# Passing the turned rows of quarters 0 and 1 to the shared expert through DRAM

## What was changed

At the end of quarter 0 and of quarter 1, ScalarE sends the whole turned quarter, with the two columns ahead of it, from `ln2T` to `lt_d`; the next quarter's first copy into `ln2T` waits for that store. SyncE loads `lt_d[0]` back into `ln2T` behind the last up projection of quarter 2, and `lt_d[1]` into `lnT` behind that of quarter 3. `turn_shared`, both `land_shared`, their eight loads of `l2r` and their places in the list are gone.

```diff
@@ stages()
-            if e in (1, 4) and ic > 0:
-                out.append(("ts", (0 if e == 1 else 4) + ic - 1))
-            if e in (2, 5) and ic == 0:
-                out.append(("ts", 3 if e == 2 else 7))
@@ DRAM
+    lt_d = dram("lt_d", [2, 128, CC, 514], BF16, "Internal")
@@ TensorE: gate()
                     elif ic == 0:
-                        t.wait_ge(s_sc, MS(f"s:halo{4 * q}"))
-                        for g in range(4 * q, 4 * q + 4):
-                            turned(t, "ts", g)
+                        t.wait_ge(s_ltl[q], 16)
@@ TensorE
-            def turn_shared(g):
-                m = l2r_no[("ts", g)]
-                t.wait_ge(s_l2r[m % 2], 16 * (m // 2 + 1))
-                b = turn_bank("ts", g)
-                for kc in range(CC):
-                    mm = t.transpose(pt[b][:, kc, :], l2r[m % 2][:, 128 * kc:128 * (kc + 1)], EYE)
-                PE(mm, f"ts{g}")
@@ VectorE
-            def land_shared(g):
...
-                DV(v.tensor_copy(lns(q)[:, :, 16 + 128 * i:144 + 128 * i], pt[1]), f"xts{g}")
@@ ScalarE: land2()
+                if i == 0 and 1 <= c <= 2:
+                    s_.wait_ge(s_lts[c - 1], 16)
...
                 SC(s_.activation(l2dst(g)[:, :, 16 + 128 * i:144 + 128 * i], pt[1], AF.Copy), f"l2t{g}")
+                if i == 3 and c < 2:
+                    s_.wait_ge(s_sc, SC.v)
+                    s_.dma_start(lt_d[c], ln2T[:, :, 14:528]).then_inc(s_lts[c], 16)
@@ ScalarE
-            def land_shared(g):
...
-                    SC(s_.activation(lns(q)[:, :, 16 + 128 * i:144 + 128 * i], pt[0], AF.Copy), f"xts{g}")
@@ SyncE: ld_l2r()
-                    what0, g0 = l2rs[m - 2]
-                    if what0 == "sd":
-                        sy.wait_ge(s_dv, MS(f"v:so{g0}"))
-                    else:
-                        sy.wait_ge(s_pe, MS(f"t:ts{g0}"))
+                sy.wait_ge(s_dv, MS(f"v:so{l2rs[m - 2][1]}"))
@@ SyncE: the list
-                if what in ("sd", "ts") and l2r_no[(what, a)] + 2 < len(l2rs):
+                if what == "sd" and l2r_no[(what, a)] + 2 < len(l2rs):
                     ld_l2r(l2r_no[(what, a)] + 2)
-                elif what == "idx":
+                if what == "u" and a in ((("S", 2), ICC - 1), (("S", 3), ICC - 1)):
+                    q = a[0][1] - 2
+                    sy.wait_ge(s_pe, MS(f"t:u{gn[a]}"))
+                    sy.wait_ge(s_lts[q], 16)
+                    sy.dma_start(lns(q)[:, :, 14:528], lt_d[q]).then_inc(s_ltl[q], 16)
+                if what == "idx":
```

More of the change, by code:

```diff
@@ L248, in build_one @@
                 turn_no[("T", a * NTT + j)] = len(turn_no)
-        if what == "ts":
-            turn_no[("ts", a)] = len(turn_no)
-        if what in ("ts", "sd"):
+        if what == "sd":
             l2r_no[(what, a)] = len(l2r_no)
@@ L270, in build_one @@
         s_l2s = [sem(f"s_l2s{i}") for i in range(2)]
+        s_lts = [sem(f"s_lts{i}") for i in range(2)]
+        s_ltl = [sem(f"s_ltl{i}") for i in range(2)]
         s_cw = [sem(f"s_cw{i}") for i in range(ICC)]
@@ L607, in _ @@
                     turn_rows(a)
-                elif what == "ts":
-                    turn_shared(a)
                 elif what == "dn":
@@ L885, in _ @@
                     land_rows(a)
-                elif what == "ts":
-                    land_shared(a)
                 elif what == "dn":
```

## The program it belongs to

```python
# x: (8, 2048, 1024) f32; one layer
x = x + W_output(sigmoid(r) * wkv(w, u, k, v))    # k, v, r: mixes of layernorm(x) and its shift by one token
h = layernorm(x)                                  # (8, 2048, 1024)
# router: softmax over 16, top 2; column 15 is the identity, 0..14 are experts (1024 -> 512 -> 1024)
routed = combine[:, 15:16] * h
for e in range(15):
    routed += combine[:, e:e+1] * (silu(h @ gate_w[e]) * (h @ up_w[e]) @ down_w[e])
# shared expert: causal convolution of 3 taps over time as gate (1024 -> 512)
gate = conv1d(h, conv_w, padding=[(2, 0)])
x = x + routed + silu(gate) * (h @ shared_up_w) @ shared_down_w
```

## Baseline

| what | value |
|---|---|
| time, median of 3 | 890.23 us (887.59 to 890.48) |
| the profiled execution, its own time | 888.94 us |
| its span, slowest core | 887.5 us (all cores 872.0 to 887.5) |
| TensorE busy | 679.2 us (77%) |
| VectorE / ScalarE / GpSimd busy | 419.4 / 325.7 / 204.3 us |
| GpSimd's DMA queue | 19744 packets, 88.85 MB, 60.8% of 16 engines' span |
| SyncE's and ScalarE's DMA queue | 12272 packets, 41.09 MB, 15.7% |
| a weight load from GpSimd, issue to landing | 26.7 us (1024 KB written) |

### Profiler output for the unedited kernel

One profiled execution on the slowest core, in us unless ns is written; L12 is line 12 of the kernel. 1 busy time (PEld: TensorE's weight loads), 2 busy tenths in 40 slices (PEclk: granted clock), 3 DMA queues, 4 the chain that ended last, 5 costly groups with the idle time before them and its releaser, 6 DMA issues.

```text
span 887.5 us, 12186 instructions; the slowest of 8 cores (872.0 to 887.5 us)
## 1 busy us (share of the span) xinstructions
PE 679.2 (77%) x3848; PEld 343.8 (39%) x3848; DVE 419.4 (47%) x714; ACT 325.7 (37%) x586; POOL 204.3 (23%) x250
## 2 busy tenths in 40 slices
PE   1586698877888985789658799769964799998391
PEld 1232243433433432344234455445532455554140
DVE  4979969976997883315515222221212122222130
ACT  4383385677554474671011222212201022221020
POOL 1000000000006023303131424421513064432132
PEclk9999799988898996999859799969987799999796
DMA  8779387656549937812798898999899979999873
GB/s 175 146 157 173 49 167 151 169 94 154 109 91 202 170 75 136 151 42 67 154 182 221 188 195 151 170 222 210 143 202 188 206 129 160 166 185 176 163 133 64
DMA packets 34392, 135.00 MB, mean 152 GB/s; under 512 B 7278, under 2 KB 7406, under 8 KB 27024
## 3 DMA queue, kind: packets, MB, share of 16 engines
q0 software_dynamic: 19744, 88.85, 60.8%
q1 hardware_dynamic: 12272, 41.09, 15.7%
q10 hardware_dynamic: 2304, 4.20, 1.3%
HBM read 164.42 MB, written 45.95 MB: 237 GB/s over the span
## 4 chain that ended last, share of the span: by engine, by line
PE 40%; DVE 19%; DMA 16%; ACT 12%; issue 10%; POOL 1%; ACTq 1%; DVEq 0%; SPq 0%; POOLq 0%
PE ps L566 9%; DMA out<-ysb,idxS 8%; PE ps L473 7%; PE ps L482 6%; PE ps L502 6%; DVE EV L679 3%; DMA l2r<-ln_d 3%; PE ps L395 3%; DVE mix L648 3%; DVE PQ L673 3%; DMA out<-ysb 3%; DVE mix L644 3%; PE ps L526 2%; PE ps L499 2%; DVE PQ L671 2%
## 5 line engine op out<-in xcount | busy, mean ns | idle before, releaser
L395 PE MATMUL ps<-mix,wqkv 128*128 128x512 bf16 x768 | 189.6, 405 | 38.1 <-DVE mix L648 23.1
L395 PEld LDWEIGHTS ps<-mix,wqkv 128*128 128x128 bf16 x768 | 77.1, 103 | 140.6 <-issue 66.8
L566 PE MATMUL ps<-wt,hE 128*128 128x512 bf16 (+1 forms) x360 | 95.5, 404 | 10.1 <-ACT ysb L1014 6.8
L986 ACT ACTIVATE sg<-ps 128x320 f32<-128x320 f32 (+1 forms) x76 | 35.3, 469 | 173.7 <-PE ps L482 101.5
L1147 POOL DMA_INDIRECT out<-ysb,idxS x45 | 69.6, 1548 | 111.5 <-DMA out<-ysb 29.6
L482 PE MATMUL ps<-xgT,wt 128*128 128x320 bf16 x480 | 77.7, 306 | 6.7 <-ACT sg L986 5.7
L811 DVE TENSOR_SCALAR ysb<-ps,tabS 128x512 f32<-128x512 f32 (+1 forms) x45 | 33.7, 748 | 102.7 <-PE ps L566 52.0
L502 PE MATMUL ps<-xgT,wt 128*128 128x320 bf16 x480 | 77.0, 304 | 0.0
L427 PE MATMUL ps<-wo_sb,yT 128*128 128x512 bf16 x256 | 64.7, 403 | 13.3 <-DVE x1r L688 13.1
L1128 POOL DMA_INDIRECT xg<-ln_d,idxS x45 | 45.7, 1016 | 116.8 <-PE ps L547 106.7
L770 DVE TENSOR_TENSOR hE<-sg,ps 128x320 bf16<-128x320 f32 x60 | 29.0, 486 | 82.1 <-PE ps L502 76.0
(11 more groups left out here) (158 smaller groups left out, 928.6 us busy)
## 6 DMA issues: line engine op xcount, KB each, us to landing
wt<-ew POOLq DMA_DIRECT2D x36, 1024.0 KB, 26.7
wb_d<-ew POOLq DMA_DIRECT2D x9, 1024.0 KB, 11.2
wt<-wb_d SPq DMA_DIRECT2D x9, 1024.0 KB, 15.0
xr<-x SPq DMA_DIRECT2D x15, 512.0 KB, 6.9
wqkv<-wqkv POOLq DMA_DIRECT2D x8, 768.0 KB, 8.5
l2r<-ln_d SPq DMA_DIRECT2D x24, 256.0 KB
x1r<-x SPq DMA_DIRECT2D x11, 512.0 KB, 8.8
out<-x1r SPq DMA_DIRECT2D x9, 512.0 KB, 6.2
```

The source lines that it names most:

```text
L395: mm = t.matmul(ps[:, bank, :], wqkv[:, d, b, kc, :], mix[s % 2][:, b, kc, :], start=(kc == 0), stop=(kc == CC - 1))
L566: mm = t.matmul(ps[0:w, 4 + h, :], hE[:, kc, o:o + w], w_dn(e)[:, kc, 512 * h:512 * (h + 1)], start=(kc == 0), stop=(kc == ICC - 1))
L986: SC(s_.activation(sg[n % 2][:, 0:w], ps[:, 2 * (n % 2), 0:w], AF.Silu), f"si{n}")
```

## Timing with the edit

Run time went up by 1.2%.

The changed kernel took 899.99 us (median of 10 runs, 896.34 to 909.05) against 890.53 us for the kernel before (885.20 to 898.55): ratio 1.0125, 95% interval 1.0078 to 1.0171. It is slower. Ratios leave out the slow executions, in which cores show a lower granted clock and the time is longer, and medians in us do not.

What follows compares the result with a forecast made beforehand. The prediction took TensorE and the DMA engines as both near full in the expert stage. It summed 890.2 - 24 (removed from TensorE's path) + 2 (second reload) + 11 (given back) = 879 us, range 864 to 892.

Steps and rivals of the forecast that it cites:

- two 1 MB stores in attention, off the path: In attention, the two added stores of 1 MB each were taken to be off the path and charged no time.
- 3.4 us a MB: DMA cost taken from the hardware queue, 15.7% of 887.5 us for 41.09 MB; about 7 us leave the expert stage.
- The 24 us removed: In the expert stage, TensorE loses 18.1 us idle waiting for reloaded rows and 5.7 us of turning matmuls, about 24 us.
- The 2 us for the second reload: The second 1 MB load starts about when the first rows are gathered for the experts; 2 us was charged for that.
- The 11 us given back: In experts with shared-expert additions, an earlier TensorE meets the same queue of weights and accumulations; 11 of the 24 us return.

## Afterwards

### Why the prediction was wrong

It forecast 879 us, faster; 899.99 us was measured. Its sum was: 24 us of TensorE's path removed, 2 us added by the load that brings the second stored quarter back, 11 us given back, and the two stores in attention at nothing.

**The step that failed: "two 1 MB stores in attention, off the path".** They are on it. ScalarE must not overwrite `ln2T` before quarter 1's store has read it, so it waits for the landing, and its order puts attention's exponentials and the second norm behind that wait. It waited 9.6 to 21.1 us on cores 0 to 3 and attention's last matmul began 16.0 us later (median). This is the main cause of the slowdown, whose ratio was 1.0125. It is shown from both sides: with quarters 2 and 3 landing in swapped buffers, the same stores and no such wait, attention's last matmul began at 330.9 us against 329.8 before, and the kernel took 0.9966 of the time before, by the two ratios 1.6% or 14 us less than the changed one; with the stores and their waits alone put into the kernel before, attention's part grew by 7.6 us and the time by 1.0% (ratio 1.0101). There the store landed sooner than in the changed kernel, after 21.2 to 28.1 us in place of 24.7 to 36.1; why is open.

**Why the store took so long.** The prediction took 3.4 us a MB from the mean of SyncE's queue. The store's rows are 514 columns, 1028 bytes, laid end to end, so nearly all start and end at odd places in DRAM, and cost 9.0 us a MB (6.2 to 13.4 on single cores). With 512 columns and as many packets they cost 2.6 us, the store landed in at most 16.9 us in place of 24.7 to 36.1 on cores 0 to 3, and the kernel took 0.9949 of the time before; that kernel leaves out the two columns ahead of each quarter, which the convolution needs. With whole rows of 528 columns, which leave out nothing, the stores landed in at most 11.6 us and the ratio was 0.9985 (0.9946 to 1.0024). The Trainium skill, "DMA: Bandwidth & Descriptors", section "How a descriptor splits into AXI transactions", says that a transfer is cut into pieces of 256 bytes, with a leftover, and that one that starts off a 256-byte boundary begins at the boundary below and pays for the bytes between, which are fetched and not used. By its rule a run of 1028 bytes needs, as an estimate, 33 beats of 32 bytes aligned and at most 40 unaligned, against 32 for 1024 bytes: up to 1.25 times. The direction agrees with the runs. The size does not, 9.0 against 2.6 us a MB being 3.4 times. The loads of the same rows cost little: the queue that holds them took 134.7 us with the buffers swapped and 138.7 in the changed kernel against 131.8 with 512 columns, hardly more than the cores of one run differ, and the first of the two landed in 5.6 to 8.1 us against 5.6 to 6.7. So the penalty is mainly the store's. Whether its odd length, its odd start in DRAM or its start in SBUF, which moved too, costs so much was not shown.

**The 24 us removed.** TensorE's wait for the rows loaded again in the experts and the turning left, as forecast: 18.1 + 5.7 us on the slowest core before (the wait 14.1 to 18.2 us on cores 0 to 3), neither in the changed kernel.

**The 2 us for the second reload were mis-sized.** The stretch from the last attention matmul to the first expert matmul grew by 5.8 us; with the reload moved behind expert 1 (and rows of 528 columns) the stretch was 119.8 us, as before (120.1), against 123.7 with those rows and the early reload. The ratio stayed at 0.9985, so the megabyte may be paid in the experts instead, whose part was 3.9 us longer; that is not shown, as single cores differ by more.

**The 11 us given back were more.** The expert part became 6.9 us shorter, 8.7 with the swapped buffers, so 15 to 17 of the 24 came back. The mechanism is the one foreseen: accumulations into the output land late, after 13.0 to 32.7 us on the chain that ended last, where the DMA share is 0.82 to 1.04. The place is not: it was expected at experts 7 and 13, where results of the shared expert are added, and it came earlier too, from expert 2 on. Five result buffers fill, and between 470 and 660 us ScalarE waits 25.0 to 31.6 us in all for them on cores 0 to 3, against 1.8 to 11.5 before. TensorE's wait for the gate activations behind them rose from between 7.5 and 8.5 us to between 14.6 and 23.3.

With these sizes and without the attention wait, 890.2 - 24 + 6 + 16 = 888 us, ratio 0.998; the runs with that wait removed or under 2 us gave 0.9949 to 0.9987. The 16 is what the experts' part left over, so this sum is bookkeeping and no test. With the wait's 16 us the sum is 904, where 899.99 was measured.

### What to carry to other kernels

A store from a buffer that is reused is a wait for whoever refills it: find the next writer, and count what else stands behind it in that engine's order, above all where DMA engines are full. Lay rows that go through DRAM so that they start and end at round places; here 4 bytes a row decided between 1.25% lost and 0.5% gained, and whole rows of 528 columns came out even. And where two resources are both near full, a wait taken from one is mostly waited for the other: of 24 us about 8 stayed, and the second reload took about 6 of them.

### What the runs showed of the hardware that was not expected

Storing 2.1 MB from SBUF to DRAM as 2048 packets of 1028 bytes, end to end, took 18.9 us of all 16 DMA engines (medians of eight cores: 31.2 us for the queue against 12.3 without the stores; 17.3 and 19.8 us in the kernels with swapped buffers and with the stores alone); the same number of packets of 1024 bytes took 5.5 us. The issue instruction on ScalarE's queue took 530 to 601 ns in both, so it gives no sign of the difference, but about 327 ns with whole rows of 528. Loads of the 1028-byte rows showed no such cost: the first landed in 5.6 to 8.1 us.
